# Weights stored in HBM in the order in which the load DMAs take them (eight-core gated MLP with top-k mask, Trainium2)

## The chip, the cores and the metric

One Trainium2 chip, all 8 NeuronCores, one program launched on every core. The cores share no work while they run: each has 1,024 of the 8,192 token rows of `x` and its own copy of all weights. Cores 0 to 3 lie on one die, 4 to 7 on the other. The metric is the device time of the slowest core in microseconds.

## What is computed

`x` is 8,192 tokens by 4,096. After a layer norm two branches are added to the input: a gated MLP with 11,008 hidden units, in which for each token the half of `silu(gate)` with the smallest magnitude is set to zero, and a dense 4,096 by 4,096 layer with bias and a small rank-128 mixture of experts.

```
xn = layernorm(x)
s = silu(xn @ w_gate.T)                     # [tokens, 11008]
_, idx = top_k(-abs(s), 5504); s[idx] = 0   # the smaller half is zeroed
attn = (s * (xn @ w_up.T)) @ w_down.T
base = xn @ W_base.T + b_base
w = normalised(relu(softmax(xn @ W_gate.T) - thr(xn)))
moe = einsum(xn @ A_w.T, w, B_w) * 2
y = x + attn + base + moe
```

## The kernel before

Each core takes its 1,024 tokens in two chunks (`CH = 2`) of 512, and a chunk in four tiles `m` of 128 tokens (`NT = 4`). All products are f16 with f32 accumulation. The chunks run the same stages one after the other:

1. **Layer norm.** SyncE loads one tile of `x` at a time (L258, 128 rows of 16 KB), VectorE normalises it (L665 to L690), TensorE transposes it (L353) and ScalarE copies the result to `xT` (L544).
2. **Gate.** 22 windows of up to 512 hidden units. Per window TensorE runs 32 k steps times 4 tiles (L370), ScalarE applies silu from PSUM into `S` (L553).
3. **Routing.** Two small products (L386, L401) and a chain of small operations.
4. **Base and selection, side by side.** TensorE runs 8 base windows `wv` of 512 outputs (L428: 128 matmuls, then 4 with the bias, L442, and 4 with the experts, L449). Meanwhile ScalarE and VectorE find each token's median magnitude by 16 bisection steps per tile (L604 on ScalarE, L782 and the small operations behind it on VectorE) and mask `S` (L815 to L825). ScalarE also has to empty the base results out of PSUM (`drain_ffn`, L589). These copies are written between its bisection steps: two after each step from step 4 of tile 0 on. Each goes into one of two halves of `ffst`, and SyncE stores it to the scratch `ffn_scr` in HBM (L265, 128 rows of 1 KB).
5. **Up.** 22 windows (L476), multiplied into the masked `S` by VectorE (L834).
6. **Transposes** of `S` (L492, L627).
7. **Down.** 8 windows `hw` of 512 outputs, each 86 k steps times 4 tiles = 344 matmuls (L519). At the end of a window VectorE adds the scratch and `x` (L848, L853) for the four tiles. SyncE moves, per tile, a store of `y` (L290, 128 rows of 2 KB), a read of the scratch (L276, rows of 1 KB) and a read of `x` (L280, rows of 2 KB); the reads for tile j + 2 are issued behind the store of tile j.

**The weight ring.** All weights come through one queue, in the order of the list `ITEMS`. GpSimd issues each item as one DMA (L321), which also casts f32 to f16, into one of three slots of `wst` (`RING = 3`, 8 KB per partition each). A usual item holds 8 k steps (`SUB = 8`) of 512 columns: 2 MB read as f32, 1 MB written. Item gj waits (L312) until the first matmul of item gj - 2 is done, so it has the time of about two items, 64 matmuls, to land. Per base window the items are four of weights, then `bb` (1 KB) and `bw` (128 KB), which also take a slot each:

```
if gj - (RING - 1) > 0:
    gpsimd.wait_ge(pWF, gj - (RING - 1))
src, t, n, is_1p = item_src(kind, meta)
...
gpsimd.dma_start(out=dst, in_=src).then_inc(dW[slot], 16)
```

**The waits around a base window.** The first matmul of tile m in window wv waits until ScalarE has emptied that tile's bank of window wv - 1, and ScalarE's copy waits until the store that used its half of `ffst` two copies ago has landed, so the copies of tiles 2 and 3 wait for the stores of tiles 0 and 1:

```
tensor.wait_ge(aFE, n_aFE(c, wv - 1, m))      # L425
...
scalar.wait_ge(dFW[p], 16 * iu)               # ahead of L589
```

**Order in HBM.** `wgT`, `wuT` (4,096 by 11,008), `wdT` (11,008 by 4,096) and `wbT` (4,096 by 4,096) are the transposed matrices, row after row. An item is a block of 1,024 rows by 512 columns, and partition p takes rows p, p + 128, ... of it: 8 runs of 2 KB, which lie 128 matrix rows apart (2 MB in `wbT` and `wdT`).

Of the kernel before, what the change touches and what calls it, by code (L numbers as in the profile page):

```python
# [5 lines left out]
F32 = mybir.dt.float32  # L6
# [5 lines left out]
H = 4096  # L12
I = 11008
O = 4096
# [31 lines left out]
SUBS_IT = _subs(IT)  # L46

ITEMS = []
for _w, _wl in WINS:
    for _k0, _nk in SUBS_KT:  # L50
        ITEMS.append(("g", (_w, _wl, _k0, _nk)))
ITEMS.append(("z", ()))
for _k0, _nk in SUBS_KT:
    ITEMS.append(("a", (_k0, _nk)))
for _wv in range(NWV):
    for _k0, _nk in SUBS_KT:
        ITEMS.append(("b", (_wv, _k0, _nk)))
    ITEMS.append(("bb", (_wv,)))
    ITEMS.append(("bw", (_wv,)))
for _w, _wl in WINS:  # L60
    for _k0, _nk in SUBS_KT:
        ITEMS.append(("u", (_w, _wl, _k0, _nk)))
for _hw in range(NWV):
    for _k0, _nk in SUBS_IT:
        ITEMS.append(("d", (_hw, _k0, _nk)))
NITEM = len(ITEMS)

NPT = 128 + NT + NT * IT


def build_program():
    nc = bass.Bass("TRN2", target_bir_lowering=False)

    x_h = nc.dram_tensor("x", [TOK, H], F32, kind="ExternalInput").ap()
    wgT_h = nc.dram_tensor("wgT", [H, I], F32, kind="ExternalInput").ap()
    wuT_h = nc.dram_tensor("wuT", [H, I], F32, kind="ExternalInput").ap()
    wdT_h = nc.dram_tensor("wdT", [I, O], F32, kind="ExternalInput").ap()
    wbT_h = nc.dram_tensor("wbT", [H, O], F32, kind="ExternalInput").ap()
    bb_h = nc.dram_tensor("bb", [1, O], F32, kind="ExternalInput").ap()
    wz_h = nc.dram_tensor("wzthrT", [H, 9], F32, kind="ExternalInput").ap()  # L80
    bthr_h = nc.dram_tensor("bthr", [128, 1], F32, kind="ExternalInput").ap()
# [4 lines left out]
    ffns_h = nc.dram_tensor("ffn_scr", [NT, NWV, 128, 512], F16,  # L86
                            kind="Internal").ap()

    def item_src(kind, meta):
        if kind in ("g", "u"):  # L90
            w, wl, k0, nk = meta
            hb = wgT_h if kind == "g" else wuT_h
            return hb[k0 * 128:(k0 + nk) * 128, w:w + wl].rearrange(
                "(t p) n -> p t n", p=128), nk, wl, False
        if kind == "b":
            wv, k0, nk = meta
            return wbT_h[k0 * 128:(k0 + nk) * 128,
                         wv * 512:(wv + 1) * 512].rearrange(
                "(t p) n -> p t n", p=128), nk, 512, False
        if kind == "d":  # L100
            hw, k0, nk = meta
            return wdT_h[k0 * 128:(k0 + nk) * 128,
                         hw * 512:(hw + 1) * 512].rearrange(
                "(t p) n -> p t n", p=128), nk, 512, False
        if kind == "z":
            return wz_h.rearrange("(t p) n -> p t n", p=128), KT, 9, False
        if kind == "a":
            k0, nk = meta
            return awT_h[k0 * 128:(k0 + nk) * 128, :].rearrange(
                "(t p) n -> p t n", p=128), nk, 128, False  # L110
        if kind == "bw":
            wv, = meta
            return bwT_h[:, wv * 512:(wv + 1) * 512], 1, 512, False
        if kind == "bb":
            wv, = meta
            return bb_h[:, wv * 512:(wv + 1) * 512], 1, 512, True
        raise AssertionError(kind)
# [58 lines left out]
    with ExitStack() as ctx:  # L176
# [126 lines left out]
        @block.gpsimd  # L303
        def _(gpsimd):
            gpsimd.dma_start(out=eye16[:, :], in_=eye_h).then_inc(dCON, 16)
            gpsimd.dma_start(out=bthr2[:, :], in_=bthr_h).then_inc(dCON, 16)
            for c in range(CH):
                for j, (kind, meta) in enumerate(ITEMS):
                    gj = c * NITEM + j
                    slot = gj % RING  # L310
# [3 lines that stand above are left out]
                    if kind in ("bw",):  # L314
                        dst = wst[:, slot * SLOTB:slot * SLOTB + 512]
                    elif kind == "bb":
                        dst = wst[0:1, slot * SLOTB:slot * SLOTB + 512]
                    else:
                        dst = wst[:, slot * SLOTB:slot * SLOTB + t * n
                                  ].rearrange("p (t n) -> p t n", t=t)  # L320
                    gpsimd.dma_start(out=dst, in_=src).then_inc(dW[slot], 16)  # L321

        @block.tensor
        def _(tensor):
# [22 lines left out]
            for c in range(CH):  # L347
                for m in range(NT):
                    tensor.wait_ge(vXN, n_vXN(c, m))
                    for k in range(KT):  # L350
# [4 lines left out]
                                         eye16[:, :]).then_inc(pLT, 1)  # L355
                gj = c * NITEM
                for wi, (w, wl) in enumerate(WINS):
# [138 lines left out]
                for hw in range(NWV):  # L496
                    for k0, nk in SUBS_IT:
# [29 lines left out]
                        gj += 1  # L527
                assert gj == (c + 1) * NITEM, (gj, NITEM)

# [363 lines left out]
```

## Time and profile before

| | |
|---|---|
| runs of the kernel before | 5811.49 and 6218.24 us, median 6014.87 us |
| profiled execution, own time | 5754.68 us |
| its span, slowest core (core 4) | 5752.8 us |
| spans of the eight cores | 5726.7 to 5752.8 us |
| mean granted TensorE clock | 0.875 to 0.877 on all cores |
| TensorE busy | 4415.8 us, 77% |
| read from HBM, per core | 1267 MB |

The profile is one execution, seen on its slowest core. Its second block cuts the span into 40 equal slices and gives each engine's busy share in tenths:

```profile
PE   5999957700699978989959999586007999689988
DVE  2000042588300000000020000525883000000000
DMA  6999957800599947999959999677006999389999
```

The two chunks show as two halves. In each, TensorE is full in gate (slices 1 to 4), has holes while VectorE and ScalarE select, and is full again in up and down. The DMA engines are near full wherever weights stream.

### The profile page before, as it was taken

How to read it: one execution, taken by the hardware profiler on the slowest of the kernel's cores; microseconds unless marked ns; L12 is line 12 of the kernel's file. 1: busy time of each engine (PE TensorE's matmuls, PEld its weight loads, DVE VectorE, ACT ScalarE, POOL GpSimd, SP SyncE). 2: the span in 40 equal slices, each digit the busy share in tenths (PEclk: the TensorE clock that was granted, in tenths of full speed). 3: DMA queues.
4: the chain of work that ended last, by engine and by line, in shares of the span. 5: the costliest groups of instructions: out<-in, count | busy, mean ns of one | idle time of the engine just before them, and what ended most of it. 6: DMA issues, size and time to landing. Idle time of an engine off the chain costs nothing.

```text
span 5752.8 us, 50709 instructions; the slowest of 8 cores (5726.7 to 5752.8 us)
## 1 busy us (share of the span) xinstructions
PE 4415.8 (77%) x20408; PEld 1986.2 (35%) x20408; DVE 1191.8 (21%) x1544; ACT 1156.3 (20%) x1490; POOL 548.4 (10%) x640
## 2 busy tenths in 40 slices
PE   5999957700699978989959999586007999689988
PEld 2444423300244433433424444232003444334333
DVE  2000042588300000000020000525883000000000
ACT  2000043577200032000020000425771000310000
POOL 0111101100011100111101111011000111001110
PEclk9999978855799978999969999788558999689999
DMA  6999957800599947999959999677006999389999
GB/s 118 146 146 146 134 81 120 122 4 0 85 150 151 149 64 104 159 169 170 161 118 146 147 146 130 89 114 123 0 0 101 150 150 150 48 119 162 165 165 145
DMA packets 669364, 682.98 MB, mean 119 GB/s; under 512 B 31184, under 2 KB 651728, under 8 KB 668112
## 3 DMA queue, kind: packets, MB, share of 16 engines
q0 software_dynamic: 631120, 612.61, 75.9%
q1 hardware_dynamic: 38016, 67.13, 3.8%
q8 instruction: 168, 2.75, 0.2%
q14 instruction: 60, 0.49, 0.0%
HBM read 1267.07 MB, written 25.17 MB: 225 GB/s over the span
## 4 chain that ended last, share of the span: by engine, by line
PE 66%; DMA 11%; ACT 11%; DVE 6%; issue 5%; DVEq 0%; ACTq 0%; SPq 0%; POOL 0%; POOLq 0%
PE q L370 21%; PE q L476 19%; PE q L519 16%; ACT sc L604 9%; PE q L428 8%; DMA wst<-wdT 7%; DMA wst<-wbT 3%; PE pt L492 2%; ACT S L627 1%; DVE st L770 1%; DMA ovr<-x 1%; DVE lns L665 1%; DVE S L834 1%; ACT S L553 0%; ACT sc L627 0%
## 5 line engine op out<-in xcount | busy, mean ns | idle before, releaser
L476 PE MATMUL q<-wst,xT 128*128 128x512 f16 (+1 forms) x5632 | 1205.4, 376 | 722.0 <-DVE S L834 702.3
L370 PE MATMUL q<-wst,xT 128*128 128x512 f16 (+1 forms) x5632 | 1218.6, 375 | 25.1 <-ACT S L553 9.4
L519 PE MATMUL q<-wst,S 128*128 128x512 f16 x4128 | 1151.3, 388 | 13.8 <-DVE ovr L853 13.8
L476 PEld LDWEIGHTS q<-wst,xT 128*128 128x128 f16 x5632 | 549.7, 98 | 1378.1 <-issue 759.5
L370 PEld LDWEIGHTS q<-wst,xT 128*128 128x128 f16 x5632 | 548.3, 98 | 695.2 <-issue 83.7
L604 ACT ACTIVATE sc<-ovr,st 128x6400 f16<-128x6400 f16 x128 | 720.6, 5630 | 193.2 <-DVE st L806 153.8
L782 DVE TENSOR_SCALAR_CACHE_REDUCE sc<-ovr,st 128x4608 f16<-128x4608 f16 x128 | 641.5, 5012 | 63.2 <-ACT sc L604 47.9
L519 PE MATMUL q<-wst,sc 128*128 128x512 f16 x1376 | 534.3, 388 | 85.6 <-DMA wst<-wdT 79.2
L519 PEld LDWEIGHTS q<-wst,S 128*128 128x128 f16 x4128 | 411.0, 100 | 523.9 <-issue 62.0
L428 PE MATMUL q<-wst,xT 128*128 128x512 f16 x2048 | 478.1, 398 | 143.7 <-DMA wst<-wbT 143.7
L848 DVE TENSOR_TENSOR ovr<-q,ffst 128x512 f32<-128x512 f32 x64 | 44.2, 690 | 1531.6 <-PE q L519 1330.1
L428 PEld LDWEIGHTS q<-wst,xT 128*128 128x128 f16 x2048 | 208.5, 102 | 412.6 <-issue 193.4
L834 DVE TENSOR_TENSOR S<-S,q 128x512 f16<-128x512 f16 (+1 forms) x176 | 107.0, 670 | 1052.5 <-PE q L476 1052.5
L321 POOL DMA_DIRECT2D wst<-wuT x176 | 154.3, 877 | 1769.2 <-PE q L476 1740.8
L553 ACT ACTIVATE S<-q 128x512 f16<-128x512 f32 (+1 forms) x176 | 89.3, 592 | 1153.2 <-PE q L370 1153.2
L321 POOL DMA_DIRECT2D wst<-wdT x176 | 153.5, 872 | 1438.6 <-PE q L519 1427.2
L627 ACT COPY sc<-pt 128x128 f16<-128x128 f16 x172 | 37.9, 267 | 1209.2 <-PE pt L492 1209.1
L321 POOL DMA_DIRECT2D wst<-wgT x176 | 154.3, 877 | 1275.8 <-PE q L370 1256.4
L696 DVE COPY g9f<-q 128x9 f32<-128x9 f32 x8 | 0.8, 160 | 1277.5 <-PE q L386 1277.5
L492 PE MATMUL pt<-eye,S 128*128 128x128 f16 x688 | 154.4, 263 | 112.3 <-ACT S L627 81.1
L519 PEld LDWEIGHTS q<-wst,sc 128*128 128x128 f16 x1376 | 137.0, 100 | 272.2 <-issue 123.8
L353 PE MATMUL pt<-eye,xn 128*128 128x128 f16 x256 | 57.6, 265 | 133.5 <-DVE xn L690 94.6
(79 smaller groups left out, 1033.3 us busy)
## 6 DMA issues: line engine op xcount, KB each, us to landing
wst<-wgT POOLq DMA_DIRECT2D x168, 1024.0 KB, 10.3
wst<-wuT POOLq DMA_DIRECT2D x168, 1024.0 KB, 10.9
wst<-wdT POOLq DMA_DIRECT2D x160, 1024.0 KB, 11.9
wst<-wbT POOLq DMA_DIRECT2D x64, 1024.0 KB, 11.3
ovr<-x SPq DMA_DIRECT2D x8, 2048.0 KB, 8.5
xs<-x SPq DMA_DIRECT2D x64, 256.0 KB, 10.0
y<-ovr SPq DMA_DIRECT2D x64, 256.0 KB, 8.0
wst<-wdT POOLq DMA_DIRECT2D x16, 768.0 KB, 9.6
```

Of the source, the lines that this page charges most:

```text
L321: gpsimd.dma_start(out=dst, in_=src).then_inc(dW[slot], 16)
L353: tensor.transpose(pt16[i % NPTB][:, :], xn16[:, k * 128:(k + 1) * 128], eye16[:, :]).then_inc(pLT, 1)
L370: mm = mark(tensor.matmul(quad[m][:, 0:wl], xT[:, k * 512 + m * 128: k * 512 + (m + 1) * 128], wst[:, slot * SLOTB + kk * wl: slot * SLOTB ...
L428: mm = mark(tensor.matmul(quad[m][:, 0:512], xT[:, k * 512 + m * 128: k * 512 + (m + 1) * 128], wst[:, slot * SLOTB + kk * 512: slot * SLO ...
L476: mm = mark(tensor.matmul(bk[:, 0:wl], xT[:, k * 512 + m * 128: k * 512 + (m + 1) * 128], wst[:, slot * SLOTB + kk * wl: slot * SLOTB + (k ...
L492: tensor.transpose(pt16[i % NPTB][:, :], S[:, m * I + kt * 128:m * I + (kt + 1) * 128], eye16[:, :]).then_inc(pST, 1)
L519: mm = mark(tensor.matmul(bk[:, 0:512], lhs, wst[:, slot * SLOTB + kk * 512: slot * SLOTB + (kk + 1) * 512], start=(k == 0), stop=(k == IT ...
L553: scalar.activation(out=S[:, m * I + w:m * I + w + wl], in_=quad[m][:, 0:wl], func=AT.Silu).then_inc(aGE, 1)
L604: scalar.activation(out=junkR, in_=sab[:, SEL_L:I], func=AT.Sign, bias=st[:, 3 * m + 2:3 * m + 3], scale=-1.0, accum_out=cl[:, 1:2]).annot ...
L627: scalar.copy(out=dst, in_=pt16[i % NPTB][:, :]).then_inc(aPT, 1)
L782: ins_cnt = vector.tensor_scalar(out=junkL, in0=sab[:, 0:SEL_L], scalar1=mid, scalar2=0.0, op0=OP.is_le, op1=OP.add, accum_out=cl[:, 0:1])
L834: dc(vector.tensor_tensor(out=S[:, m * I + w:m * I + w + wl], in0=S[:, m * I + w:m * I + w + wl], in1=quad[g % 6][:, 0:wl], op=OP.mult), vPC)
```

## The change

The host no longer passes the four transposed matrices. It cuts them into the items, in the order of `ITEMS`, lays each item out as [128 partitions, k steps, columns] and concatenates these blocks into four flat vectors `wgF`, `wuF`, `wbF`, `wdF`. Each entry of `ITEMS` gets an index into a table of offsets, and `item_src` returns a slice of the flat vector viewed with the partition outermost. In HBM partition p's share of an item is now one run of `nk * wl` f32 values, 16 KB for the usual item, and the whole item is one run of 2 MB. What lands in `wst` is the same, byte for byte, and so are the items, their order, the ring, the waits, the queues and every instruction of the other engines. The items `z`, `a`, `bb` and `bw` are unchanged. The host's rearrangement lies outside the measured time.

```diff
+FLAT_OFF = {"g": [], "u": [], "b": [], "d": []}
+_off = {"g": 0, "u": 0, "b": 0, "d": 0}
+def _flat_item(kind, nk, wl):
+    FLAT_OFF[kind].append(_off[kind])
+    _off[kind] += 128 * nk * wl
 for _w, _wl in WINS:
     for _k0, _nk in SUBS_KT:
-        ITEMS.append(("g", (_w, _wl, _k0, _nk)))
+        ITEMS.append(("g", (_w, _wl, _k0, _nk, len(FLAT_OFF["g"]))))
+        _flat_item("g", _nk, _wl)
...
     def item_src(kind, meta):
-        if kind in ("g", "u"):
-            w, wl, k0, nk = meta
-            hb = wgT_h if kind == "g" else wuT_h
-            return hb[k0 * 128:(k0 + nk) * 128, w:w + wl].rearrange(
-                "(t p) n -> p t n", p=128), nk, wl, False
...
+        if kind in ("g", "u", "b", "d"):
+            wl = meta[1] if kind in ("g", "u") else 512
+            nk = meta[-2]
+            fi = meta[-1]
+            off = FLAT_OFF[kind][fi]
+            ln = 128 * nk * wl
+            return FLATS[kind][off:off + ln].rearrange(
+                "(p t n) -> p t n", p=128, t=nk), nk, wl, False
...
+            nk_, wl_ = blob.shape[0] // 128, blob.shape[1]
+            parts.append(np.ascontiguousarray(
+                blob.reshape(nk_, 128, wl_).transpose(1, 0, 2)).ravel())
```

## Rows read from the trace of the kernel before

**Rows 1.** The page: its first line, and the DMA queue of the weights.

```profile
span 5752.8 us, 50709 instructions; the slowest of 8 cores (5726.7 to 5752.8 us)
...
q0 software_dynamic: 631120, 612.61, 75.9%
```

**Rows 2.** Windows: us, busy PE, PEld, DVE, ACT, POOL, granted clock, DMA share, GB/s.

```profile
90.00:698.00 608.00, 594.89 (x2691) 261.87 (x2691) 0.00 (x0) 45.62 (x95) 72.76 (x83) 1.00 1.01 142
780.00:1120.00 340.00, 254.92 (x1092) 109.30 (x1091) 127.51 (x138) 130.85 (x72) 37.13 (x48) 0.86 0.76 114
1120.00:1490.00 370.00, 25.70 (x120) 11.45 (x117) 299.07 (x332) 265.73 (x90) 3.50 (x4) 0.54 0.10 15
1490.00:2110.00 620.00, 595.52 (x2788) 272.50 (x2788) 55.70 (x89) 22.69 (x101) 72.75 (x83) 0.97 0.97 139
```

**Rows 3.** Windows of TensorE alone in down: first window of each chunk, then other seven.

```profile
2203.80:2281.50 77.70, 76.50 (x344) 0.97 1.02 137
...
5144.10:5741.30 597.20, 543.52 (x2407) 0.97 1.04 161
...
2281.50:2871.20 589.70, 544.18 (x2408) 0.97 1.08 166
```

**Rows 4.** Waits, whole span: us in total, times, longest.

```profile
ACT ffst L589 <- PE q L449: 351.8, 16, 28.4
...
PE q L428 <- DMA wst<-wbT: 143.7, 15, 11.8
...
PE q L519 <- DMA wst<-wdT: 79.2, 41, 5.1
```

**Rows 5.** DMA issues of the page: KB each, median us from issue to landing.

```profile
wst<-wgT POOLq DMA_DIRECT2D x168, 1024.0 KB, 10.3
wst<-wuT POOLq DMA_DIRECT2D x168, 1024.0 KB, 10.9
wst<-wdT POOLq DMA_DIRECT2D x160, 1024.0 KB, 11.9
wst<-wbT POOLq DMA_DIRECT2D x64, 1024.0 KB, 11.3
```

**Rows 6.** DMA of the second layer norm, window 2880:2960.

```profile
ovr<-x SPq DMA_DIRECT2D x4, 2048.0 KB, 8.0
```

**Rows 7.** Timeline from one base window's end to the next one's.

```profile
806.47 1.03 PE L442 MATMUL q<-wst,ones 1*128 1x512 f16 x4
807.41 1.85 POOL L321 DMA_DIRECT2D wst<-wbT  x2 [6.42 <-PE q L442]
...
818.44 0.59 ACT L589 CAST ffst<-q 128x512 f16<-128x512 f32 x1 [0.49 <-DMA ffn_scr<-ffst]
...
819.46 8.44 PE L428 MATMUL q<-wst,xT 128*128 128x512 f16 x32 [10.98 <-DMA wst<-wbT]
828.14 20.88 PE L428 MATMUL q<-wst,xT 128*128 128x512 f16 x96 [0.24 <-DMA wst<-wbT]
848.96 1.03 PE L442 MATMUL q<-wst,ones 1*128 1x512 f16 x4
```

**Rows 8.** DMA queues, windows 18:25 and 27:33: packets, MB, share of 16 engines.

```profile
q0 software_dynamic: 1114, 1.12, 116.7%
...
q1 hardware_dynamic: 107, 1.75, 84.2%
q0 software_dynamic: 122, 0.12, 15.6%
```

**Rows 9.** DMA queues, window 2284:2294, ten us behind a boundary of down windows.

```profile
q0 software_dynamic: 1051, 1.06, 72.8%
q1 hardware_dynamic: 819, 1.24, 39.1%
```

**Rows 10.** Timeline of TensorE, down: one of the waits behind that boundary.

```profile
2308.50 0.58 PE L519 MATMUL q<-wst,sc 128*128 128x512 f16 x1 [3.45 <-DMA wst<-wdT]
```

More of the change, by code:

```diff
@@ L56 @@
     for _k0, _nk in SUBS_KT:
-        ITEMS.append(("b", (_wv, _k0, _nk)))
+        ITEMS.append(("b", (_wv, _k0, _nk, len(FLAT_OFF["b"]))))
+        _flat_item("b", _nk, 512)
     ITEMS.append(("bb", (_wv,)))
@@ L61 @@
     for _k0, _nk in SUBS_KT:
-        ITEMS.append(("u", (_w, _wl, _k0, _nk)))
+        ITEMS.append(("u", (_w, _wl, _k0, _nk, len(FLAT_OFF["u"]))))
+        _flat_item("u", _nk, _wl)
 for _hw in range(NWV):
     for _k0, _nk in SUBS_IT:
-        ITEMS.append(("d", (_hw, _k0, _nk)))
+        ITEMS.append(("d", (_hw, _k0, _nk, len(FLAT_OFF["d"]))))
+        _flat_item("d", _nk, 512)
 NITEM = len(ITEMS)
+FLAT_LEN = dict(_off)
 NPT = 128 + NT + NT * IT
@@ L74, in build_program @@
     x_h = nc.dram_tensor("x", [TOK, H], F32, kind="ExternalInput").ap()
[L75 to L78, printed above, removed]
+    wgF_h = nc.dram_tensor("wgF", [FLAT_LEN["g"]], F32,
+                           kind="ExternalInput").ap()
+    wuF_h = nc.dram_tensor("wuF", [FLAT_LEN["u"]], F32,
+                           kind="ExternalInput").ap()
+    wbF_h = nc.dram_tensor("wbF", [FLAT_LEN["b"]], F32,
+                           kind="ExternalInput").ap()
+    wdF_h = nc.dram_tensor("wdF", [FLAT_LEN["d"]], F32,
+                           kind="ExternalInput").ap()
     bb_h = nc.dram_tensor("bb", [1, O], F32, kind="ExternalInput").ap()
@@ L87, in build_program @@
                             kind="Internal").ap()
+    FLATS = {"g": wgF_h, "u": wuF_h, "b": wbF_h, "d": wdF_h}
     def item_src(kind, meta):
-        if kind in ("g", "u"):
-            w, wl, k0, nk = meta
-            hb = wgT_h if kind == "g" else wuT_h
-            return hb[k0 * 128:(k0 + nk) * 128, w:w + wl].rearrange(
-                "(t p) n -> p t n", p=128), nk, wl, False
[L95 to L104, printed above, removed]
+        if kind in ("g", "u", "b", "d"):
[6 more added lines that the diff above has]
+                "(p t n) -> p t n", p=128, t=nk), nk, wl, False
         if kind == "z":
@@ L864, with flat_items @@
                              ).reshape(NCORE * TOK, H)
-    wgT = np.ascontiguousarray(np.asarray(L0_attn_w_gate, np.float32).T)
-    wuT = np.ascontiguousarray(np.asarray(L0_attn_w_up, np.float32).T)
-    wdT = np.ascontiguousarray(np.asarray(L0_attn_w_down, np.float32).T)
-    wbT = np.ascontiguousarray(np.asarray(L0_ffn_W_base, np.float32).T)
+    wgT = np.asarray(L0_attn_w_gate, np.float32).T
+    wuT = np.asarray(L0_attn_w_up, np.float32).T
+    wdT = np.asarray(L0_attn_w_down, np.float32).T
+    wbT = np.asarray(L0_ffn_W_base, np.float32).T
+    def flat_items(kind, src):
+        parts = []
+        for kd, meta in ITEMS:
+            if kd != kind:
+                continue
+            if kind in ("g", "u"):
+                w, wl, k0, nk = meta[0], meta[1], meta[2], meta[3]
+                blob = src[k0 * 128:(k0 + nk) * 128, w:w + wl]
+            elif kind == "b":
+                wv, k0, nk = meta[0], meta[1], meta[2]
+                blob = src[k0 * 128:(k0 + nk) * 128, wv * 512:(wv + 1) * 512]
+            else:
+                hw, k0, nk = meta[0], meta[1], meta[2]
+                blob = src[k0 * 128:(k0 + nk) * 128, hw * 512:(hw + 1) * 512]
+            nk_, wl_ = blob.shape[0] // 128, blob.shape[1]
+            parts.append(np.ascontiguousarray(
+                blob.reshape(nk_, 128, wl_).transpose(1, 0, 2)).ravel())
+        return np.concatenate(parts)
+    wgF = flat_items("g", wgT)
+    wuF = flat_items("u", wuT)
+    wbF = flat_items("b", wbT)
+    wdF = flat_items("d", wdT)
     bb = np.ascontiguousarray(np.asarray(L0_ffn_b_base, np.float32)
@@ L882 @@
     nc = build_program()
-    shared = dict(wgT=wgT, wuT=wuT, wdT=wdT, wbT=wbT, bb=bb, wzthrT=wzthrT,
+    shared = dict(wgF=wgF, wuF=wuF, wdF=wdF, wbF=wbF, bb=bb, wzthrT=wzthrT,
                   bthr=bthr, awT=awT, bwT=bwT, eye=eye)
```

## The prediction, as it was put on record

> **What bounds the kernel now.** I read first the page's line of the span and the line of the weights' DMA queue [rows 1], then the span cut into stages [rows 2, 3], then the waits [rows 4], and last the places where a transfer is waited for, in the timeline and in the DMA view of short windows [rows 5 to 10]. The edit touches only how weight items are read, so the question at each stage is whether anything waits for them.
>
> Gate and up don't wait. Their stretches of 608 and 620 us have TensorE busy 595 and 596 us at a clock of 1.00 and 0.97 [rows 2]. An item lands 10.3 or 10.9 us after its issue [rows 5]; a gate window of four items takes 608/21 = 29 us, so an item lasts 7.2 us and has about 14 us to land. Selection behind the base windows (370 us, DMA share 0.10) doesn't either: it is the chain of ScalarE and VectorE [rows 2].
>
> Two stages wait. In **base**, TensorE waits 143.7 us for `wbT` in 15 waits [rows 4]. It counts, although base looks like cover for the selection: ScalarE waits 351.8 us for base matmuls (L449) [rows 4], because its copies stand between its bisection steps. So until the eighth base window is emptied, a microsecond lost or won by base moves the selection by as much. One window lasts 848.96 - 806.47 = 42.5 us for 128 matmuls [rows 7].
>
> In **down**, the first window of a chunk, beside which SyncE moves nothing, lasts 77.7 us. The other seven last 589.7/7 = 84.2 us in chunk one (the stretch ends 1.3 us behind the last matmul, so 84.0) and 597.2/7 = 85.3 us in chunk two [rows 3]. The wait for `wdT` is 79.2 us in all [rows 4]; the rest of the excess is matmuls at the lower clock after such a wait: after one of 3.45 us a matmul is shown at 0.58 us [rows 10].
>
> **What the change does to a transfer.** Today the weights' queue has 631,120 packets for 612.61 MB, 970 bytes written each [rows 1]: one packet per run of 2 KB read, 1 KB written. Afterwards partition p reads one run of 16 KB. That such a run goes as one packet is seen on the `x` tiles: 107 packets, 1.75 MB, so 16 KB each [rows 8]. I expect 128 packets per item, 8 per DMA engine, instead of 1,024.
>
> For the bare transfer this brings little. In window 18:25, with three items queued, 1,114 packets went in 7 us: 1,114 x 2 KB / 7 us = 326 GB/s read [rows 8]. The `x` tile, 2 MB in rows of 16 KB without a cast, lands in 8.0 us [rows 6]. Against 10.3 to 11.9 us of an item [rows 5], of which part is the item queued ahead, I put a lone item afterwards at 8 us. No row shows a casting packet of 16 KB; the bounds are 8.0 us and today's 11.3.
>
> **What it does beside another queue.** In window 27:33 an `x` tile in 16 KB packets met weight items in small ones. The weights moved 122 packets, the tile 107: about one for one, though the bytes stood at 0.12 to 1.75 MB, and the weights fell from 159 to 20 packets per us [rows 8]. So the engines alternate by packet, and who has the large packets gets the bandwidth. Today the weights have small ones and lose to SyncE; afterwards SyncE's packets of 1 and 2 KB lose to the weights. This turns around two places.
>
> The Trainium skill says the same in "DMA: Bandwidth & Descriptors", section "Queues, rings and completion order": an engine takes turns between queues at packet granularity. By that rule, the trace agrees with 122 against 107.
>
> *Down.* Within 10 us behind a boundary the weights moved 1,051 packets and SyncE's queue 819, 1.24 MB [rows 9]. The weights' 1,051 x 2 KB / 10 us = 215 GB/s, while an item per 6.9 us (32 matmuls of 0.216 us) needs 304. Afterwards SyncE gets one small packet per 16 KB packet, plus what is left when the weights' queue is empty. Total in that window was 215 + 124 = 339 GB/s [rows 9]; a down window needs 22.5 MB of weights and 4 x 0.64 MB for SyncE in about 75 us, 335 GB/s. It just fits, spread over the window. SyncE's transfers become later, from 10 to perhaps 20 us each. Behind them waits VectorE's addition for tiles 2 and 3; these free PSUM banks needed one window later, 75 us, so nothing else is late. I price a down window at the undisturbed 77.7 us: 7 x (84.0 - 77.7) + 7 x (85.3 - 77.7) = 44 + 53 = **-97 us**. Bounds: all of it, or half (-48) if HBM and not the taking of turns is the limit.
>
> *Base.* At the end of a window two weight items are issued together, at 807.41. Tile 0's and 1's stores follow within about 2 us, behind two copies of 0.59 us. The first item is taken up at 819.46, the second was waited for a further 0.24 us until 828.14; the copy of tile 3, which waits for tile 1's store, starts at 818.44 [rows 7]. So today store and first item land together. Afterwards each engine has 16 large packets ahead of or between the 16 small ones of the two stores, and by the count of one for one the second store lands with the *second* item. The first item lands earlier, 807.41 + 8.0 = 815.4 [rows 6], which helps only tiles 0 and 1: the first matmul of tile 3 waits for ScalarE's copy of tile 3 (L425). If two items need 8.0 + 6.3 us (14.3, the second at the `x` tile's pace of about 6.3 us per 2 MB, an estimate from 8.0 less 1.7 of latency), the store lands at 821.7; if they need as long as today, at 827.7. With 0.5 us to the copy, 0.59 for it [rows 7] and 0.4 to TensorE, the window goes on at 823.2 or 829.2 instead of 819.46: +3.8 or +9.7 us. The second item is there by then, so nothing is waited for later. I take 5, nearer to the lower end, since the lone item price is also nearer to the `x` tile's. There are 7 such boundaries per chunk: 14 x 5 = **+70 us**. Lower bound: if the stores aren't held up, the window starts with the first item, 815.4 + 0.5 against 819.46: 14 x -3.5 = -49. Upper: 14 x 9.7 = +136.
>
> *The rest.* GpSimd's issue of 0.9 us per item (1.85 for two) [rows 7] may shrink to that of 128 rows; it lies inside the wait counted above. Gate and up: nothing, as TensorE hides an item of 7.2 us as long as the DMA engines need less. The second `x` tile of chunk one meets weights with equal packets: +1 us, left out. Clock: TensorE already keeps 1.00 through gate [rows 2], so fuller down windows should keep it.
>
> **Sum**, against the profiled execution's 5754.68 us: 5754.7 - 97 + 70 = **5728 us**. That execution is 4% below the median of 6014.87, which lies between a run of 5811 and one of 6218; I give the time for executions like the first two.
>
> **Rivals.**
>
> *B, the stores are not starved* (the cast splits packets, or the engines share by bytes): base gives -49, down -97: 5609 us. For it: every weight item then lands faster and both stages gain. Against it: the count of 122 to 107 [rows 8]. The Trainium skill has a rule here too ("DMA: Bandwidth & Descriptors", section "Latency and other measured facts"): rows at a pitch of 2 MiB read more slowly than a contiguous layout, and `wbT` and `wdT` have such a step. The trace doesn't bear it out, as `wbT` lands in 11.3 and `wuT`, without that pitch, in 10.9 us [rows 5]; if it held, both stages would gain as in B, and I give it 0.04 of B's chance.
>
> *C, nothing moves*: the view is still issued as 2 KB runs, or the limit of both stages is HBM shared by cores that run in step. Then 5755 us. For it: 326 and 339 GB/s look like one ceiling [rows 8, 9]. Against it: the weights' share fell when SyncE's packets came.
>
> *D, base takes the upper price and down gives half*: +136 - 48 = +88, 5843 us.
>
> *E, slower by one mechanism*: a casting packet of 16 KB is slower than eight of 2 KB. Place: gate and up, where an item has 7.2 and 7.0 us of DMA time. It decides from there: each further 0.1 us per item costs 0.1 x 528 items = 53 us, so an item of 7.3 us gives about 5870 with the base term. For it: no row shows such a packet. Against it: uncast ones run at the `x` tile's 8.0 us landing, no slower than today's.
>
> **How the numbers follow.** My forecast A (both terms) 0.36, B 0.26, C 0.12, D 0.12, E 0.14. A alone spans 5690 to 5795. The predicted time is A's, 5728. The range leaves out most of E and the far end of B: 5605 to 5860. About 2% (115 us) is what a measurement can tell here. Faster by over 2% (below 5640) is most of B, 0.22; slower (above 5870) is most of E and the edge of D, 0.16; within is 0.62.
>
> **What would show it.** The weights' queue has near 90,000 packets instead of 631,120 (C wrong). The wait of L519 for `wdT` falls from 79 us to under 20 and down windows last about 77.7 us. A new wait appears at L428 on ScalarE's copies, ScalarE's wait for `ffn_scr` stores (L589) grows, and a base window lasts 46 to 48 us; if it lasts under 41, B is right. If gate's 29 us per window grows, E. The forecast is most easily wrong in the taking of turns between one queue's 16 KB and the other's 1 KB packets.

## The result, and the profile after

| | before | after |
|---|---|---|
| median of all runs | 5771.32 us (33 runs) | 5746.18 us (35 runs) |
| ratio after to before | | 0.9963, 95% interval 0.9952 to 0.9974 |
| span of the profiled execution | 5752.8 us | 5734.3 us |
| spans of its eight cores | 5726.7 to 5752.8 us | 5716.1 to 5734.3 us |

(The ratios leave out executions in which the cores of a die ran at a lower clock, which reach 6386 and 6487 us and touch both kernels alike; without them the medians are 5763 and 5743 us.) The kernel became 0.4% faster, clear of noise and far less than what either of its two stages moved.

The page of the changed kernel, its DMA packets, the weights' queue, and its DMA issues (KB each, median us from issue to landing). Lines of the source moved by 13: L428 is L441 here, L519 is L532, L589 is L602.

```profile
span 5734.3 us, 50709 instructions; the slowest of 8 cores (5716.1 to 5734.3 us)
...
q0 software_dynamic: 104784, 612.61, 61.7%
...
wst<-wgF POOLq DMA_DIRECT2D x168, 1024.0 KB, 8.6
wst<-wuF POOLq DMA_DIRECT2D x168, 1024.0 KB, 9.6
wst<-wdF POOLq DMA_DIRECT2D x160, 1024.0 KB, 11.4
wst<-wbF POOLq DMA_DIRECT2D x64, 1024.0 KB, 9.9
...
xs<-x SPq DMA_DIRECT2D x64, 256.0 KB, 19.0
y<-ovr SPq DMA_DIRECT2D x64, 256.0 KB, 13.0
```

Against [rows 1] and [rows 5]: 104,784 packets instead of 631,120 carry the same 612.61 MB, in 61.7% instead of 75.9% of the engines' time, and every item lands earlier. SyncE's pieces land later: `xs` took 10.0 us before and takes 19.0.

The waits, whole span (us in total, times, longest):

```profile
PE q L441 <- DMA wst<-wbF: 109.1, 14, 9.3
ACT ffst L602 <- DMA ffn_scr<-ffst: 106.9, 32, 6.3
...
PE q L441 <- ACT ffst L602: 72.5, 28, 5.8
```

These are core 2's; [rows 4] has core 4's of the kernel before, and the cores of that kernel differ. On the mean of the eight cores TensorE's wait for base weights fell from 125 to 109 us, its wait for ScalarE's copies rose from 11 to 67 us, and ScalarE's wait for its stores to `ffn_scr` from 23 to 101 us. Before, the wait for copies was absent on core 4 and on three others, 17.9 us in 2 waits on core 2 and at most 44.4 us in 5 waits, on core 0; now every core has 28 waits, two at each of the 14 boundaries.

The stages on all cores. The table is worked out from the timeline of TensorE on each of the eight cores, averaged: *base* is from its first L428 matmul to the last window's bias matmul, *selection* from there to the end of TensorE's long wait in up, *down* from first to last L519 matmul. All other stages (layer norm, gate and routing, up, transposes) agree within 2.2 us.

| us per chunk (first, second) | before | after | change, both chunks |
|---|---|---|---|
| base | 321.9, 319.6 | 346.6, 344.7 | +49.8 |
| selection behind it | 388.9, 387.2 | 393.1, 392.4 | +9.4 |
| down | 665.6, 666.2 | 628.7, 628.2 | -74.9 |

Two large changes of opposite sign, with -16 us left on the average core. The table compares one execution of each kernel, and the one of the kernel before was a short one: in e1, e3 and e6 below, whose down weights come in the same small packets, down takes 670 to 673 us per chunk. Against those, down gained up to 88 us and not 75.

**Down**, windows of TensorE alone: the first window of a chunk, then the other seven.

```profile
2240.90:2318.60 77.70, 77.15 (x346) 0.97 0.78 138
2318.60:2867.70 549.10, 527.28 (x2406) 0.99 0.95 178
5093.30:5171.00 77.70, 76.41 (x347) 0.98 0.84 141
5171.00:5722.60 551.60, 529.85 (x2405) 0.99 0.93 174
```

The others last 78.4 and 78.8 us each instead of 84.0 and 85.3 [rows 3]. The clock granted in them is 0.99 instead of 0.97. The DMA queues in a ten-us window 2.4 us behind a boundary, 2321:2331 (packets, MB, share):

```profile
q0 software_dynamic: 191, 1.31, 82.6%
q1 hardware_dynamic: 345, 0.52, 16.1%
```

In the like window of before, SyncE's queue moved 819 packets and the weights 1.06 MB [rows 9]; now 345 and 1.31 MB.

**Base**, one boundary on the timeline (core 2), to be laid beside [rows 7]:

```profile
1004.30 0.53 POOL L334 DMA_DIRECT2D wst<-wbF  x1 [6.46 <-PE q L455]
...
1005.26 0.53 POOL L334 DMA_DIRECT2D wst<-wbF  x1 [0.43 <-issue]
...
1006.04 5.64 ACT L617 ACTIVATE sc<-ovr,st 128x6400 f16<-128x6400 f16 x1
...
1012.60 1.01 PE L441 MATMUL q<-wst,xT 128*128 128x512 f16 x2 [7.22 <-DMA wst<-wbF]
...
1015.82 0.59 ACT L602 CAST ffst<-q 128x512 f16<-128x512 f32 x1 [4.04 <-DMA ffn_scr<-ffst]
...
1016.55 0.59 PE L441 MATMUL q<-wst,xT 128*128 128x512 f16 x1 [2.95 <-ACT ffst L602]
...
1018.79 0.59 ACT L602 CAST ffst<-q 128x512 f16<-128x512 f32 x1 [2.38 <-DMA ffn_scr<-ffst]
...
1019.52 4.78 PE L441 MATMUL q<-wst,xT 128*128 128x512 f16 x12 [2.38 <-ACT ffst L602]
```

The first item is used 8.3 us after its issue; before it took 819.46 - 807.41 = 12.0. But after two matmuls TensorE stops for the copy of tile 2, then for that of tile 3, and each copy stops for a store. It goes on 15.2 us after the issue instead of 12.0. The bisection step at 1006.04 ends before the first of these stores has landed, so here it delays nothing; e8 comes back to it. In the five us 1009:1014, while the first store and the weight items were both under way, the two queues took turns about one for one, though a packet of the one holds 8 KB written and of the other 1 KB (16 packets of the first line and 2 of the second have four bytes; without them it is 122 to 123):

```profile
q0 software_dynamic: 138, 1.00, 95.5%
q1 hardware_dynamic: 125, 0.13, 8.9%
```

### The profile page after: what moved, and what is told of

Read it like the earlier page. It is cut to its first block, busy times and chain, and to the rows that moved or that the text cites. A ratio compares the mean times of both kernels' runs of the same rounds, so it can differ in the third digit from the quotient of the medians.

```text
span 5734.3 us, 50709 instructions; the slowest of 8 cores (5716.1 to 5734.3 us)
## 1 busy us (share of the span) xinstructions
PE 4395.4 (77%) x20408; PEld 1980.3 (35%) x20408; DVE 1191.8 (21%) x1544; ACT 1151.1 (20%) x1490; POOL 344.7 (6%) x640
## 3 DMA queue, kind: packets, MB, share of 16 engines
q0 software_dynamic: 104784, 612.61, 61.7%
## 4 chain that ended last, share of the span: by engine, by line
PE 67%; ACT 11%; DMA 10%; DVE 6%; issue 5%; DVEq 0%; ACTq 0%; SPq 0%; POOL 0%; POOLq 0%
PE q L383 21%; PE q L489 19%; PE q L532 16%; ACT sc L617 9%; PE q L441 8%; DMA wst<-wdF 5%; DMA ffn_scr<-ffst 4%; PE pt L505 2%; ACT S L640 1%; DVE st L783 1%; DMA ovr<-x 1%; DVE lns L678 1%; DVE S L847 1%; ACT S L566 0%; ACT sc L640 0%
## 5 line engine op out<-in xcount | busy, mean ns | idle before, releaser
L532 PE MATMUL q<-wst,S 128*128 128x512 f16 x4128 | 1130.7, 382 | 26.5 <-DVE ovr L866 26.5
L441 PE MATMUL q<-wst,xT 128*128 128x512 f16 x2048 | 491.3, 403 | 181.6 <-DMA wst<-wbF 109.1
L532 PEld LDWEIGHTS q<-wst,S 128*128 128x128 f16 x4128 | 405.9, 98 | 524.6 <-issue 49.9
L532 PE MATMUL q<-wst,sc 128*128 128x512 f16 x1376 | 525.6, 382 | 19.3 <-DMA wst<-wdF 18.7
L441 PEld LDWEIGHTS q<-wst,xT 128*128 128x128 f16 x2048 | 207.6, 102 | 464.6 <-issue 250.5
L640 ACT COPY sc<-pt 128x128 f16<-128x128 f16 x172 | 37.8, 267 | 1207.9 <-PE pt L505 1207.9
L334 POOL DMA_DIRECT2D wst<-wuF x176 | 93.3, 530 | 1838.5 <-PE q L489 1816.7
L532 PEld LDWEIGHTS q<-wst,sc 128*128 128x128 f16 x1376 | 135.3, 98 | 192.9 <-issue 38.3
L334 POOL DMA_DIRECT2D wst<-wdF x176 | 93.3, 530 | 1413.0 <-PE q L532 1384.7
L334 POOL DMA_DIRECT2D wst<-wgF x176 | 93.3, 530 | 1340.4 <-PE q L383 1318.2
## 6 DMA issues: line engine op xcount, KB each, us to landing
wst<-wdF POOLq DMA_DIRECT2D x160, 1024.0 KB, 11.4
```

Source lines behind the costliest of these rows:

```text
L441: mm = mark(tensor.matmul(quad[m][:, 0:512], xT[:, k * 512 + m * 128: k * 512 + (m + 1) * 128], wst[:, slot * SLOTB + kk * 512: slot * SLO ...
L532: mm = mark(tensor.matmul(bk[:, 0:512], lhs, wst[:, slot * SLOTB + kk * 512: slot * SLOTB + (kk + 1) * 512], start=(k == 0), stop=(k == IT ...
L640: scalar.copy(out=dst, in_=pt16[i % NPTB][:, :]).then_inc(aPT, 1)
```

## The experiments

Ratios are to the kernel before, timed alongside. Stage times are the means over cores as in the table above, first and second chunk, of one execution each.

**e1: the same contiguous layout, but small runs.** Is it the place of the data in HBM, or the length of a run?

```diff
-                "(p t n) -> p t n", p=128, t=nk), nk, wl, False
+                "(t p n) -> p t n", p=128, t=nk), nk, wl, False
...
-                blob.reshape(nk_, 128, wl_).transpose(1, 0, 2)).ravel())
+                blob.reshape(nk_, 128, wl_)).ravel())
```

> All weights flat and every item one run of 2 MB in HBM, as in the changed kernel, but inside an item the order is k step, partition, column, so partition p still takes 8 runs of 2 KB, 256 KB apart. Only the place of the data changes, not the size of a packet. Theory (engines take turns by packet, size decides): as the kernel before, ratio 0.999 to 1.001, 631,000 packets in the weights' queue, base windows 41 to 43 us, down windows after the first 84 to 85 us. Rival (a contiguous item is read faster by HBM): as the changed kernel, ratio about 0.996, down windows near 79, base windows near 44.5.

Ratio 1.0002 (0.9985 to 1.0018). Its page:

```profile
q0 software_dynamic: 631120, 612.61, 75.9%
```

Packets and share are those of [rows 1] to the digit. Items land in 10.4 (`wgF`), 11.0, 11.4 and 11.3 us (`wbF`), base takes 323.8 and 321.7 us, down 672.6 and 672.5. A contiguous item by itself brings nothing; all effects of the change, good and bad, come with the longer run.

**e2 and e3: one stage at a time.** e2 has only the down weights flat, e3 only the base weights; the others are read from the transposed matrices as before.

```diff
+    OLD = {"g": wgT_h, "u": wuT_h, "b": wbT_h}
...
+        if kind in OLD:
...
+            return OLD[kind][k0 * 128:(k0 + nk) * 128,
+                             c0:c0 + wl].rearrange(
+                "(t p) n -> p t n", p=128), nk, wl, False
```

This is e2; in e3 `OLD` holds gate, up and down.

> Only the down weights flat in 16 KB runs; gate, up and base weights as in the kernel before. Theory: down keeps its whole gain, 85 us over two chunks, and base is as before (41 to 43 us per window, no wait of TensorE at L428's line for ScalarE's copies); ratio 0.985. Rival (what was gained in down and lost in base hang together by HBM, clock or skew between cores): ratio above 0.990.

Ratio 0.9869 (0.9851 to 0.9887), which is -76 us, where 85 were expected. Down took 629.9 and 635.3 us, base 324.2 and 319.5, selection 388.9 and 387.0. TensorE's wait for down weights fell from 79.2 us [rows 4] to:

```profile
PE q L540 <- DMA wst<-wdF: 19.8, 20, 2.8
```

> Only the base weights flat in 16 KB runs. Theory: down as before (84 to 85 us), base windows near 44.5 us at the 7 boundaries inside base; the eighth boundary, against the first up items, is as before. 14 x 3.5 = 49 us more, ratio 1.008. Rival (base windows got longer for another reason, such as the up items or the cores' skew): ratio 1.000.

Base took 350.6 and 345.1 us, selection 388.9 and 386.9, down 671.9 and 671.2. Only one of its times, 5823.68 us, can be compared, so there is no ratio and no interval; against 5769 us, the like median of the kernel before alongside, it makes +54 us, where 49 were expected. Both new waits of the changed kernel are there, and down's is as before:

```profile
ACT ffst L610 <- DMA ffn_scr<-ffst: 111.7, 30, 8.8
PE q L540 <- DMA wst<-wdT: 82.7, 37, 5.6
PE q L449 <- ACT ffst L610: 78.0, 28, 6.6
```

So gain and loss are independent: -76 and +54 make -22 us, against -21 for the whole change. Selection's extra 5 us per chunk is in neither, so it came in only where up weights had long packets too. That fits the eighth boundary, where the last base window's stores meet the first two up items, and in e5, where no copy waits for a recent store, it is gone; a run with up weights alone in long packets was not made.

**e4 and e11: the length of the packets.** The changed kernel with the runs cut.

```diff
-                    gpsimd.dma_start(out=dst, in_=src).then_inc(dW[slot], 16)
+                    cap = {} if kind in ("z", "bb", "bw", "a") else {
+                        "max_dma_last_dim": 4096}
+                    gpsimd.dma_start(out=dst, in_=src, **cap
+                                     ).then_inc(dW[slot], 16)
```

> The changed kernel with each weight packet capped at 4 KB read, 2 KB written, in the same contiguous layout. Theory: the weights' share against SyncE's packets lies between 1 to 1 and 8 to 1, so down keeps most of its gain (windows 79 to 82), and in base 64 packets of 4 KB stand against 16 small ones per engine, so the stores land before the second item does and no boundary gets longer (windows 41 to 42.5). Ratio 0.985 to 0.992, lower than the changed kernel's 0.996. Rival (base is slower because the items themselves come later): ratio 0.996 or above.

> The changed kernel with weight packets capped at 8 KB read, 4 KB written. Theory (turns by packet): between e4's 4 KB and the full 16 KB: the down stage, 666 us before, 655 with 4 KB and 628 with 16 KB, takes 635 to 645; the base stage, 320 us before and with 4 KB, 346 with 16 KB, takes 320 to 335. Rival (long runs count for themselves, by a threshold between 4 and 16 KB): it equals one of its two neighbours in both stages.

| bytes read per packet | packets, weights' queue | base | selection | down |
|---|---|---|---|---|
| 2 KB (before) | 631,120 | 321.9, 319.6 | 388.9, 387.2 | 665.6, 666.2 |
| 4 KB (e4) | 325,968 | 320.5, 320.0 | 389.8, 389.3 | 659.1, 651.8 |
| 8 KB (e11) | 178,512 | 340.3, 337.3 | 391.9, 391.4 | 638.8, 633.8 |
| 16 KB (after) | 104,784 | 346.6, 344.7 | 393.1, 392.4 | 628.7, 628.2 |

e4's ratio is 0.9942 (0.9924 to 0.9960); e11 has one time that can be compared, 5741.52 us, and no ratio. Down falls with every step, so there is no threshold behind which long runs count for themselves; single steps of under 10 us are no larger than what executions with equal packets differ by (666 to 673 us at 2 KB). Base is untouched at 4 KB and then rises; at 8 KB it was already 2 to 5 us above what I expected. At 4 KB down gained only 21 us where I had expected most of the gain, so e4's ratio missed its range of 0.985 to 0.992.

**e5 and e6: the stores stay starved, but nobody waits for them.** Base uses all four halves of `ffst` for its copies; two of them were idle in this stage. A copy then waits for a store some 40 us old. e6 does the same to the kernel before.

```diff
-                    p = j % 2
+                    p = j % 4
...
-                    iu = c * 16 + j // 2
+                    iu = c * 8 + j // 4
```

SyncE's stores take the same four halves, with a semaphore each, and its reads in down wait on these.

> The changed kernel, but base uses all four halves of ffst for its copies instead of two, so ScalarE's copies of tiles 2 and 3 no longer wait for the stores of tiles 0 and 1 (copy j waits for store j - 4, some 40 us old). The stores, the packets and all weight transfers stay. Theory (base was lengthened through ScalarE's wait for starved stores): base windows fall from 44 to 46 us to 39 to 41, where the first weight item's landing sets them, the wait of TensorE for ScalarE's copies is gone, selection behind base is back near 387 us; with down's gain kept, ratio 0.980 to 0.986. Rival (base items themselves land later beside the stores): base windows stay above 44 and the ratio at 0.996.

> The same four halves in the kernel before, with its 2 KB runs. Theory: small, since there the stores land together with the first item: base windows 40 to 42 us, ratio 0.997 to 1.000. If it gains as much as e5 does against the changed kernel (over 1%), the wait for the stores was the bound of base before as well, and the change did not create it.

e5: ratio 0.9816 (0.9763 to 0.9869), base 309.8 and 307.6 us, selection 387.8 and 386.9, down 632.6 and 633.7. e6: 1.0002 (0.9985 to 1.0018), base 323.6 and 320.2. In e5 one wait of base is left, and the one for the copies is down to 1.0 us:

```profile
L443 PE MATMUL q<-wst,xT 128*128 128x512 f16 x2048 | 479.2, 399 | 118.0 <-DMA wst<-wbF 117.0 <-ACT ffst L604 1.0
```

Freed of the stores, base is 37 us per chunk shorter than in the changed kernel and 12 us shorter than before: that is the faster landing of the first item, which the starved stores had covered up. In the kernel before the same edit moves nothing, so the wait for stores became a cost only with the long packets.

**e7: down without SyncE's traffic**, in the kernel before. The edit takes out the reads of the scratch and of `x` and all stores but the last window's:

```diff
-                def ep_store(j):
+                for j in range((NWV - 1) * NT, NWV * NT):
...
-                ep_read(0)
-                ep_read(1)
-                for j in range(NWV * NT):
-                    ep_store(j)
-                    if j + 2 < NWV * NT:
-                        ep_read(j + 2)
```

> The kernel before with SyncE's traffic taken out of down: the reads of the scratch and of x are left out, and only the last window's y is stored (the additions become copies of the same length, so the output lacks both terms and most of y). Theory (down's excess comes from SyncE's packets beside the weights): every down window lasts 77 to 78 us, the stage 622 us per chunk instead of 666, the wait for down weights falls from 79 to under 10 us. Rival (HBM can't feed the weights of two cores at this pace): the stage stays above 645 us.

Down took 607.5 and 607.4 us, 75.9 us per window, with 2 KB runs and all eight cores reading; 622 had been expected. Base stayed at 322.5 and 318.9. The stretches of down on core 5, and the wait for down weights on the slowest core:

```profile
2204.10:2811.50 607.40, 598.78 (x2752) 1.00 1.08 148
5005.10:5613.70 608.60, 598.67 (x2752) 1.00 1.07 145
```

```profile
PE q L497 <- DMA wst<-wdT: 5.7, 8, 1.3
```

All of down's excess before, 666 - 607.5 = 58 us per chunk, came with SyncE's transfers; the change, which keeps every byte of them, gets back 37 of it. The 77.7 us that I took for an undisturbed window was itself 2 us long. It is the first window behind the transposes, with a clock of 0.97 [rows 3] against 1.00 here, and core 4's was one of the longest: on the mean core it lasts 76.2 to 76.5 us in all three kernels. The other seven windows last 84.2 us before at a granted clock of 0.97, 78.9 in the changed kernel at 0.99 and 75.9 in e7 at 1.00.

**e8, e9, e10: is there more in base?** e8 is e5 with the items of a base window as b0, bb, b1, bw, b2, b3 (and their matmuls in that order). e9 is e5, and e10 is e8, with ScalarE copying all four tiles behind every second bisection step instead of two behind each:

```diff
-                        elif pend_ffn and (m >= 1 or it >= 4):
-                            drain_ffn()
-                            if pend_ffn:
+                        elif (pend_ffn and (m >= 1 or it >= 4)
+                              and it % 2 == 0):
+                            for _ in range(NT):
                                 drain_ffn()
```

> e5 with the items of a base window reordered: b0, bb, b1, bw, b2, b3 instead of b0, b1, b2, b3, bb, bw, so that at no place two 2 MB items are issued with less than one item's matmuls left to hide them. Theory: the boundary wait of 10 to 12 us per base window goes; windows 30 to 34 us, base 240 to 270 us per chunk instead of 320, selection follows by as much because ScalarE's copies wait less; ratio 0.955 to 0.968. Rival (selection, not base, is what ends last once base is shorter): base gets shorter and the time from its end to up longer by as much, ratio as e5.

I was wrong here. e8 has spans of 5685 to 5715 us, longer than e5's 5643 to 5660. Its two times that can be compared, 5716.60 and 5730.19 us, lie 0.8% below the kernel before's 5771 alongside, without an interval, where over 3% had been expected. In e8 the bias matmul stands three items earlier in the last window, so base and selection are to be added: 722.9 and 720.0 us against e5's 697.6 and 694.5. A window boundary of e8 on the timeline (core 5), and TensorE's wait for the copies over the whole span:

```profile
980.28 15.66 PE L445 MATMUL q<-wst,xT 128*128 128x512 f16 x64 [3.99 <-DMA wst<-wbF]
...
995.65 1.08 ACT L608 CAST ffst<-q 128x512 f16<-128x512 f32 x2 [31.07 <-PE q L445]
...
996.39 0.86 PE L445 MATMUL q<-wst,xT 128*128 128x512 f16 x2 [0.45 <-ACT ffst L608]
996.62 5.64 ACT L623 ACTIVATE sc<-ovr,st 128x6400 f16<-128x6400 f16 x1
...
1002.24 1.07 ACT L608 CAST ffst<-q 128x512 f16<-128x512 f32 x2
...
1002.97 9.09 PE L445 MATMUL q<-wst,xT 128*128 128x512 f16 x30 [5.72 <-ACT ffst L608]
...
PE q L445 <- ACT ffst L608: 86.3, 28, 5.7
```

The wait at the boundary is now ScalarE's bisection step of 5.63 us, which stands between its copies of tiles 1 and 2. The wait of some 10 us for the transfer had hidden it. That reading is tested by e9 and e10.

> e5 (changed kernel, four halves of ffst, items of base in their old order), with ScalarE copying all four tiles of a base window behind one bisection step, every second step, instead of two tiles behind each step. Theory: in this order the first weight item's landing sets the window (about 40 us), not ScalarE, so nothing changes against e5: base near 309 us per chunk, ratio 0.980 to 0.984.

> The reordered items of e8 with ScalarE's four copies at once. Theory (in e8 the bisection step of 5.8 us that stands between the copies of tiles 1 and 2 held TensorE at each window's third tile): that wait goes, a base window falls from 43 to 34 to 37 us, base plus selection from 722 to 660 to 680 us per chunk, ratio 0.968 to 0.976. Rival (in e8 base was slow because the small items' place in the ring delays the large ones): windows stay above 41 us and the ratio above 0.984.

e9: ratio 0.9818 (0.9766 to 0.9871), base and selection 697.8 and 694.5, as e5. e10: ratio 0.9774 (0.9732 to 0.9816), just short of the 0.976 expected, with 679.5 and 680.4 us; its windows last 35.5 to 37.8 us on core 5, one 41.6, and there TensorE's wait for the copies is down to:

```profile
PE q L445 <- ACT ffst L608: 6.1, 14, 0.4
```

Copying at once does nothing while the transfer's wait covers it, and some 40 us per chunk once it doesn't. e10 is the fastest kernel found, 2.3% ahead of the kernel before and 1.9% ahead of the changed one.

## Where the prediction was right, and the step that failed

**The outcome.** 5728 us was forecast, 5746 measured, inside the range of 5605 to 5860, and both mechanisms held. The size of the change did not. Against the kernel before's median of 5771, 5728 is -43 us, while the measured ratio makes -21 us (5771 x 0.0037). The step that failed is the pricing of the two terms, -97 for down and +70 for base, and the time that their sum was set against. Down measured -75 (at most -88), base +59, so the -27 is -16 on the average core. And the sum was set against a single execution at 5754.7 us, 9 us below the median of like executions and 17 us below the median of all. That 5728 came within 18 us of the result is in part luck: both terms were priced too high, and they have opposite signs.

**Turns by packet: right, in both directions.** The count of 122 to 107 [rows 8] carried the whole prediction. The changed kernel shows it again beside the stores, 122 to 123. e1 shows that only the run's length matters, e4 and e11 that more length gives more.

**Down, -97: the mechanism right, the size a quarter too large; -75.** One part of the error took core 4's windows for all: 84.0 and 85.3 us there, while on the average core they were (666 - 77.7)/7 = 84.0 in both chunks. That costs 9 us. The rest is that windows came down to 78.7 and not 77.7 (14 us): TensorE's wait for down weights is still 18.7 us in 21 waits, and SyncE's queue still gets 345 packets in ten us. As the execution before was a short one, this split is good to some 10 us. That the rest of the excess was matmuls at the lower clock was read rightly: the trace grants half the clock from 2307.1 to 2313.9 us, around the matmul of [rows 10], and over these windows the granted clock rose from 0.97 to 0.99 with the change. "It just fits" was right for HBM's rate: the 25.1 MB that the prediction counts for a window went in 78.9 us, 319 GB/s. SyncE's transfers became 9 us later, as expected, and no wait of TensorE came of it. The lower bound, half of the gain, was not needed.

**Base, +70: +59, right sign and place.** The working said that TensorE would stand for ScalarE's copies, these for stores, and that it would go on between 3.8 and 9.7 us later than before. The timeline above shows just this, in two stops, 3.2 us later in all. I took 5 between the bounds; per boundary inside base it was 49.8/14 = 3.6 us, at the lower bound. The mechanism held to the detail: in the trace's packet records the second item ends at 1018.18 and the second store at 1018.35. Only the choice was too high: both items were in 13.9 us after the first one's issue, where the lower bound had 14.3 and the upper 20.3. No row showed the 1.7 us of latency in the lower bound; in the trace before, the first packet of an `x` tile in the second layer norm starts 1.0 us behind its issue, and the packets take 6.4 to 7.1 us against the 6.3 assumed. Against the choice of 5 stands that I counted 7 boundaries per chunk where 8 bear on the time: the last window's stores meet two up items, and selection waits for its last copies. That omitted term is the +9.4 us under selection.

**The rivals.** B (stores not starved) fell: ScalarE's wait for its stores grew from 23 to 101 us, e3 lost 54 us, and e5 shows what B would have been worth, 37 us per chunk in base. B's variant, that a step of 2 MB in HBM is slow in itself, got nothing from e1: without the step and with the same packets the ratio is 1.0002. The page named for it ("DMA: Bandwidth & Descriptors", section "Latency and other measured facts", in the Trainium skill) measures something else, copies between HBM tensors with 2 MiB from one partition's row to the next. In `wbT` the rows of neighbouring partitions lie 16 KB apart and the 2 MB are inside a partition, so e1 neither bears out nor contradicts the page. C (nothing moves, or HBM as the limit) fell: the changed kernel moves the same bytes in down in 37 us less per chunk, and in e7 weights in 2 KB runs come at one down window in 75.9 us on all cores. E (slow casting packets) fell: items land in 8.6 and 9.6 us instead of 10.3 and 10.9 [rows 5], gate and up unchanged. Its price was also summed wrongly: the 528 items include down's 176, and gate and up alone have 352, which is 35 us for each 0.1 us. D's upper price for base did not come.

**What was foreseen for the profile.** "Near 90,000 packets" was 104,784: 75,776 for the rearranged weights, 18,832 for `z`, `a`, `bw`, `bb` and constants, and 10,176 of four bytes. The wait for `wdF` under 20 us, the new wait at L428, the longer wait at L589: all there. A base window of "46 to 48 us" was 44.4 to 45.7 on the cores' means, from 40.9 to 42.5 before.

## What to carry to other kernels

When a layout makes one queue's packets longer, ask what the *other* queues on the same DMA engines carry. Here the long packets won bandwidth from them, which helped where no wait for those others reached TensorE (down, -75 us) and hurt where ScalarE waited for one of them (base, +50 us). Give such transfers slack (another buffer, a wait on an older one) in the same edit; here that turned 0.4% into 1.8%. A wait that goes may only have covered the next one: e8 took away a wait of some 10 us for data and met a 5.6 us instruction that had stood behind it. And price a change on the mean of the cores and of several executions: one core of one execution was 9 us off here in one term.

## What the runs showed of the hardware that was not expected

- Contiguity in HBM beyond the single run made no difference that these runs can tell: eight runs of 2 KB at a step of 2 MB (5.6 MB in `wgT`) or of 256 KB, ratio 1.0002 (0.9985 to 1.0018).
- The effect of packet size on the sharing grows over the whole way from 2 to 16 KB, and in base it starts only between 4 and 8 KB (321, 320, 339, 346 us).
- A casting DMA of 16 KB runs had no penalty: the same 612.61 MB took 61.7% of the engines' time instead of 75.9%. GpSimd's issue of an item took 530 ns instead of 877.
